# Selector broadcasts moved into the first scan pass, and a final stage whose row tiles overlap, in an eight-core Mamba and FFN kernel

## The chip, the cores and the metric

The kernel runs on the eight cores of one Trainium2 chip. Each core computes one batch element with no exchange between cores. The time of a run is the device time of the slowest core in microseconds. Each core has a TensorE (PE) for matmuls into PSUM, a VectorE (DVE), a ScalarE (ACT), a GpSimd (POOL) and a SyncE (SP). All of them run their own instructions in program order and wait for one another by semaphores. SP and POOL issue the DMAs here.

## The reference

For one batch element `x` is 2048 x 1024; `LN` is a LayerNorm over the last axis without weights.

```python
xz = LN(x) @ W_in                      # 1024 -> 2 x 2048
x, z = split(xz); x = silu(causal_conv4(x) + conv_b)
dt_in, B, C = split(x @ W_x)           # 1024, 16, 16 columns
dt = softplus(dt_in @ W_dt + b_dt);  A = -exp(A_log)
state[i,s] = exp(dt*A)[i,s]*state[i,s] + dt*B[s]*x[i]      # scan over the 2048 positions
y = (sum_s state[i,s]*C[s] + x) * silu(z)
x1 = x_in + LN(y @ W_out)
out = x1 + LN(LN(x1) @ W_ffn[idx] + b[idx])                # idx = argmax of 8
```

## The kernel before

`KB.op` records every operation with the ranges that it reads and writes (by buffer name and columns). `resolve` turns each overlap into a semaphore wait: a reader waits for the last writer of any overlapping range, a writer for the earlier readers too. DMAs on one queue that are issued before the first of them is needed share a group, and whoever needs one of them waits for the whole group. `emit` then writes each engine's operations in the order in which Python recorded them. So the order of the code is the order of each queue, and an operation that stands behind a waiting one waits with it. Each matmul that accumulates into a PSUM bank counts as a writer of that bank and waits for the matmul before it.

The stages, with the names of the code (the sequence is cut into two halves of 1024 positions):

- P1 (`emit_p1_lt`): LayerNorm of eight row tiles, transposed into `arena`. P2 (`emit_p2_ct`): 32 column tiles of `x @ W_in`, then convolution and silu, spilled to `d_xconv` and `d_sz`. For the first half both run at the start; for the second half they are laid between the scan passes of the first half.
- P3a (`emit_p3a_half`): `x @ W_x`. First 64 matmuls for B and C (L554) into 16-partition staging rows in `big_b`. Then `dt_in`, 16 groups of 16 matmuls (L598). Every position's B and C must stand on all 128 partitions for the scan: `rep_unit(which, s)` broadcasts state `s` of B (`which` 0) or C (`which` 1) by two matmuls with a 16 x 128 selector as weights (L575), each followed by a ScalarE copy to `big_a` (L586); the two PSUM banks psC and psD take turns. After each of eight column pairs of `dt_in` two units for C follow, and at the end 16 units for B: these overwrite the part of `big_a` that the `dt_in` matmuls read. In the second half `big_a` is first reloaded from `d_xconv` by 16 DMAs on SP (L541).
- P3b (`emit_p3b`): softplus of `dt` for one of 16 channel tiles (`it`). P4 (`emit_p4`): the scan pass of that tile. For each of the 16 states `s`: Exp on ScalarE (L710, two buffers), product with B (L716), scan (L723, in the second half L737), product with C (L745) into one of two leaf buffers, `L0n` for even and `L1n` for odd `s`, which are summed by pairs into `L2n` (L753), by fours (L759, L764) and into an accumulator (L769, L773). The leaf buffers lie in `big_b` at columns 17920, 18944 and 19968, 1024 columns each. The selectors lie at `SEL0` = 18432, 128 columns for each `s`, so the selectors for `s` 0 to 3 share columns with `L0n`, 4 to 11 with `L1n` and 12 to 15 with `L2n`.
- The final stage (`emit_tail`) for 16 row tiles `lt` of 128 rows: LayerNorm of the mix (`ln_ops`: eight VectorE instructions with two small ScalarE ones before the last), sum with `x` (L1010), LayerNorm, eight transposes on TensorE with ScalarE copies (L1024, L1030), 16 FFN matmuls into psC and psD (L1046), their eviction with the bias (L1053), LayerNorm, sum (L1064), store of `y` (L1069). `emit_mix(lt + 2)` is recorded behind `emit_tail(lt)`: for `lt` + 2 below 8 it is one load from `d_mix` (L975), from 8 on it is `y @ W_out` for that tile, 32 matmuls (L983) with two ScalarE evictions (L990).

Of the kernel before, what the change touches and what calls it, by code (L numbers as in the profile page):

```python
# [22 lines left out]
class KB:  # L23
# [10 lines left out]
    PSUM_KEYS = frozenset(["psA", "psB", "psC", "psD", "psE", "psT", "psU"])  # L34
# [154 lines left out]
def build_nc():  # L189
# [28 lines left out]
    with ExitStack() as es:  # L218
# [32 lines left out]
        psE = pt("psE", [128, 512], F32)  # L251
        psT = pt("psT", [128, 1024], BF16)
# [168 lines left out]
        def emit_p2_ct(h, cti, ct_order):  # L421
# [13 lines left out]
            for lc2 in range(2):  # L435
                ps, pk = next_ps()
                for dt_ in range(8):
# [6 lines left out]
                    kb.op("tensor", f_mm, r=[WI, LN1T], w=[pk])  # L444
# [91 lines left out]

        def emit_p3a_half(h):
            if h == 1:
                for ct in range(16):
# [3 lines left out]
                    kb.op("sync", f_rx, kind="dma", r=[("d_xconv", ct * 2 + 1, ct * 2 + 2)],  # L543
# [4 lines left out]
            for which in (1, 0):  # L548
                col0 = 1024 if which == 0 else 1040
                ps, pk = (psD, "psD") if which == 0 else (psC, "psC")  # L550
                for lc2 in range(2):
                    for ct in range(16):
# [6 lines left out]
                        kb.op("tensor", f_mm, r=[WX_ALL, ("big_a", 0, 16384)], w=[pk])  # L559
# [8 lines left out]
            repc = [0]  # L568
            def rep_unit(which, s):
                bb = 0 if which == 0 else 16384  # L570
                for lc2 in range(2):
                    repc[0] += 1
                    ps, pk = (psC, "psC") if repc[0] % 2 == 0 else (psD, "psD")
                    def f_mm(e, which=which, s=s, lc2=lc2, ps=ps):
                        return e.matmul(  # L575
                            ps[:, 0:512],
                            big_b[0:16, SEL0 + s * 128:SEL0 + (s + 1) * 128],
                            big_b[0:16, REP_STG[which] + lc2 * 512:REP_STG[which] + lc2 * 512 + 512],
                            start=True, stop=True)
                    kb.op("tensor", f_mm,  # L580
                          r=[("big_b", SEL0 + s * 128, SEL0 + (s + 1) * 128),
                             ("big_b", REP_STG[which] + lc2 * 512,
                              REP_STG[which] + lc2 * 512 + 512)],
                          w=[pk])
                    def f_ev(e, bb=bb, s=s, lc2=lc2, ps=ps):
                        return e.copy(  # L586
                            big_a[:, bb + s * HF + lc2 * 512:bb + s * HF + lc2 * 512 + 512],
                            ps[:, 0:512])
                    kb.op("scalar", f_ev, r=[pk],
                          w=[("big_a", bb + s * HF + lc2 * 512,  # L590
                              bb + s * HF + lc2 * 512 + 512)])
            base = 8192 if h == 0 else 0
            for dp in range(8):
                for lc2 in range(2):
                    ps, pk = next_ps()
                    for ct in range(16):
# [6 lines left out]
                        kb.op("tensor", f_mm, r=[WX_ALL, ("big_a", 0, 16384)], w=[pk])  # L603
# [7 lines left out]
                rep_unit(1, dp * 2)  # L611
                rep_unit(1, dp * 2 + 1)
            for s in range(NS):
                rep_unit(0, s)

# [82 lines left out]
        def emit_p4(half, it):  # L698
# [7 lines left out]
            for s in range(NS):  # L706
# [50 lines left out]
                if s % 4 == 3:  # L757
# [14 lines left out]
                    else:  # L772
# [3 lines left out]
                              r=[LK[0], YA], w=[YA])  # L776
            YF = ("bigf", T0, T0 + 1024)
# [134 lines left out]
        for n2 in range(2):  # L912
# [5 lines left out]
            def f_ev(e, n2=n2):  # L918
                return e.tensor_copy(
                    bigf[:, T1 + 1056 + n2 * 512:T1 + 1056 + n2 * 512 + 512], psE[:, 0:512])  # L920
            kb.op("vector", f_ev, r=["psE"],
                  w=[("bigf", T1 + 1056 + n2 * 512, T1 + 1056 + n2 * 512 + 512)])
        BEFF = ("bigf", T1 + 1056, T1 + 1056 + 1024)
# [71 lines left out]
        def emit_tail(lt):  # L995
# [137 lines left out]
```

How the kernel before makes its waits and increments, by code:

```python
                def body(eng):  # L155
                    for o in eng_ops:
                        for (s, v) in o["waits"]:
                            eng.wait_ge(sems[s], v)
                        inst = o["fn"](eng)
                        if o["marked"]:
                            s, v, inc = o["token"]
                            inst.then_inc(sems[s], inc)
                    if engname == "sync":
                        for (s, v) in final_waits:
                            eng.wait_ge(sems[s], v)
```

## Time and profile before

| | us |
|---|---|
| time, median of 3 runs (lowest, highest) | 4815.68 (4813.01, 4819.36) |
| time of the profiled execution | 4813.13 |
| its span on the slowest core (all cores 4791.5 to 4811.6) | 4811.6 |
| VectorE busy | 2964.7 |
| TensorE busy | 1741.8 |
| ScalarE busy | 1089.1 |

The span runs from the first to the last instruction of the slowest core; the time has about 1.5 us more around it. The busy sums cover stages that are limited by different engines, so each stage is read in its own stretch of the timeline.

### The profile page before, as it was taken

The page shows a single profiled execution, that of the slowest core. Times are in us where ns is not written, and L with a number is a line of the kernel's source. Part 1 is how long each engine was busy: PE and PEld are TensorE (multiplying, and loading weights), DVE is VectorE, ACT ScalarE, POOL GpSimd, SP SyncE. Part 2 cuts the span into 40 slices and gives each one's busy share as a digit, 9 for nine tenths or more (in the row PEclk, how much of TensorE's full clock was granted, in tenths as well). Part 3 has the DMA queues.
Part 4 walks back from the last instruction along what each step waited for, and adds up shares of the span by engine and source line. Part 5 has one row for each costly group of instructions (what it writes and reads, how often), then busy time and mean ns, then how long its engine had stood idle before and what let it go on. Part 6 is the DMA issues. An engine that isn't in the chain of part 4 may idle for free.

```text
span 4811.6 us, 21522 instructions; the slowest of 8 cores (4791.5 to 4811.6 us)
## 1 busy us (share of the span) xinstructions
PE 1741.8 (36%) x3461; PEld 347.6 (7%) x3461; DVE 2964.7 (62%) x3227; ACT 1089.1 (23%) x1550; POOL 183.2 (4%) x337
## 2 busy tenths in 40 slices
PE   2775870001002333444378410110332421125564
PEld 0221110000000000000011000000000000001110
DVE  3220018888888777777600488888888888354334
ACT  2220132222222222222201322222222322000000
POOL 0211000000000000000000000010100000000000
PEclk9996555555555555555555555555555555555555
DMA  2664000000000111111100110010100000310000
GB/s 57 124 130 70 0 5 13 13 22 15 20 11 20 28 27 28 29 30 27 34 30 0 18 26 13 13 31 13 29 15 16 24 9 9 96 44 27 18 27 22
DMA packets 70933, 142.42 MB, mean 30 GB/s; under 512 B 10030, under 2 KB 10158, under 8 KB 70678
## 3 DMA queue, kind: packets, MB, share of 16 engines
q0 software_dynamic: 33328, 61.13, 8.1%
q1 hardware_dynamic: 37478, 79.92, 5.0%
q8 instruction: 40, 0.66, 0.1%
q14 instruction: 87, 0.71, 0.1%
HBM read 151.80 MB, written 37.75 MB: 39 GB/s over the span
## 4 chain that ended last, share of the span: by engine, by line
DVE 53%; PE 23%; issue 11%; ACT 6%; DMA 5%; SPq 1%; DVEq 1%; ACTq 0%; POOL 0%; POOLq 0%
DVE big_b L737 12%; DVE big_b L723 12%; DVE big_b L745 6%; DVE sm L716 6%; DVE bigf L773 2%; DMA sm<-d_sz 2%; PE psE L598 2%; PE psA L598 2%; PE psB L439 2%; PE psE L439 2%; PE psA L439 2%; PE psB L598 2%; DVE big_b L759 2%; DVE big_b L764 2%; PE psC L1046 2%
## 5 line engine op out<-in xcount | busy, mean ns | idle before, releaser
L710 ACT ACTIVATE bigf<-bigf,pa 128x1024 f32<-128x1024 f32 x512 | 584.4, 1147 | 1748.1 <-DVE big_b L737 853.8
L723 DVE TENSOR_TENSOR_SCAN big_b<-bigf,sm 128x1024 bf16<-128x1024 f32 x256 | 586.6, 2292 | 129.3 <-ACT bigf L710 87.0
L737 DVE TENSOR_TENSOR_SCAN big_b<-bigf,hcol,sm 128x1024 bf16<-128x1024 f32 x256 | 601.8, 2351 | 46.9 <-DVE sm L716 43.8
L687 DVE TENSOR_TENSOR bigf<-bigf 128x512 f32<-128x512 f32 x64 | 41.3, 685 | 631.8 <-ACT bigf L681 631.8
L745 DVE TENSOR_TENSOR big_b<-big_b,big_a 128x1024 bf16<-128x1024 bf16 x512 | 351.7, 687 | 27.9 <-DVE big_b L737 0.9
L716 DVE TENSOR_TENSOR sm<-sm,big_a 128x1024 bf16<-128x1024 bf16 x512 | 350.6, 685 | 1.8 <-DVE sm L693 0.2
L409 PE MATMUL psT<-big_b 128*128 128x128 bf16 x32 | 8.5, 265 | 671.5 <-DVE big_b L402 663.1
L439 PE MATMUL psB<-arena,big_b 128*128 128x512 bf16 x344 | 168.4, 490 | 226.2 <-ACT bigf L670 107.2
L439 PE MATMUL psA<-arena,big_b 128*128 128x512 bf16 x336 | 163.8, 487 | 227.4 <-ACT bigf L670 158.3
L439 PE MATMUL psE<-arena,big_b 128*128 128x512 bf16 x344 | 168.8, 491 | 164.6 <-ACT bigf L670 106.9
L656 PE MATMUL psE<-arena,big_b 128*128 128x512 bf16 x168 | 98.8, 588 | 355.1 <-ACT bigf L670 333.2
L656 PE MATMUL psA<-arena,big_b 128*128 128x512 bf16 x168 | 98.7, 588 | 337.2 <-ACT bigf L670 315.3
L656 PE MATMUL psB<-arena,big_b 128*128 128x512 bf16 x176 | 103.5, 588 | 279.4 <-ACT bigf L670 256.4
L469 DVE COPY tails<-convh 128x3 f32<-128x3 f32 x16 | 4.0, 250 | 207.4 <-ACT convh L447 207.4
L479 DVE SCALAR_TENSOR_TENSOR convh<-convh,wcol 128x1024 f32<-128x1024 f32 x96 | 123.4, 1285 | 10.0
L773 DVE TENSOR_TENSOR bigf<-bigf,big_b 128x1024 f32<-128x1024 f32 x96 | 117.6, 1225 | 11.0 <-DVE big_b L764 1.4
L960 ACT ACTIVATE statn<-statn,cpool 128x1 f32<-128x1 f32 x48 | 14.2, 295 | 485.2 <-DVE statn L956 485.2
L1024 PE MATMUL psT<-big_b 128*128 128x128 bf16 x64 | 17.0, 265 | 274.7 <-DVE big_b L1015 257.7
L693 DVE TENSOR_TENSOR sm<-bigf,sm 128x1024 bf16<-128x1024 f32 x32 | 39.2, 1225 | 120.1 <-DMA sm<-d_sz 119.8
L598 PE MATMUL psA<-big_a,big_b 128*128 128x512 bf16 x176 | 103.2, 586 | 24.6
L598 PE MATMUL psE<-big_a,big_b 128*128 128x512 bf16 x176 | 103.2, 586 | 24.6
L838 PE MATMUL psC<-big_b,arena 128*128 128x512 bf16 x128 | 75.1, 587 | 80.0 <-ACT big_b L846 62.1
(167 smaller groups left out, 2604.5 us busy)
## 6 DMA issues: line engine op xcount, KB each, us to landing
big_b<-w_in POOLq DMA_DIRECT2D x64, 256.0 KB, 4.3
sm<-ffn_w POOLq DMA_DIRECT2D x64, 256.0 KB, 5.6
convh<-x SPq DMA_DIRECT2D x16, 512.0 KB, 3.6
big_b<-w_dt POOLq DMA_DIRECT2D x32, 256.0 KB, 4.1
sm<-d_xconv SPq DMA_DIRECT2D x32, 256.0 KB, 3.5
sm<-d_sz SPq DMA_DIRECT2D x32, 256.0 KB, 3.9
d_yg<-big_b SPq DMA_DIRECT2D x32, 256.0 KB, 2.5
bigf<-x SPq DMA_DIRECT2D x16, 512.0 KB, 4.2
```

Source lines behind the costliest of these rows:

```text
L439: return e.matmul(ps[:, 0:512], big_b[:, rbase + lane * 1024 + dt_ * 128:rbase + lane * 1024 + dt_ * 128 + 128], arena[:, dt_ * 1024 + lc2 ...
L479: return e.scalar_tensor_tensor(convh[:, 1027:1027 + 1024], convh[:, k:k + 1024], wcol[:, ct * 4 + k:ct * 4 + k + 1], convh[:, 1027:1027 + ...
L598: return e.matmul(ps[:, 0:512], big_b[:, ct * 1056 + dp * 128:ct * 1056 + dp * 128 + 128], big_a[:, ct * 1024 + lc2 * 512:ct * 1024 + lc2 ...
L656: return e.matmul(ps[:, 0:512], big_b[:, WDTn + par * 1024 + dp * 128:WDTn + par * 1024 + dp * 128 + 128], arena[:, base_h + dp * 1024 + l ...
L710: return e.activation(bigf[:, T1 + sp * 1024:T1 + (sp + 1) * 1024], bigf[:, DTB:DTB + 1024], AF.Exp, scale=pa[:, it * 16 + s:it * 16 + s + 1])
L716: return e.tensor_mul(sm[:, 6144:7168], sm[:, par * 1024:(par + 1) * 1024], big_a[:, s * HF:(s + 1) * HF])
L723: return e.tensor_tensor_scan(big_b[:, HLn:HLn + 1024], bigf[:, T1 + sp * 1024:T1 + (sp + 1) * 1024], sm[:, 6144:7168], 0.0, ALU.mult, ALU ...
L737: return e.tensor_tensor_scan(big_b[:, HLn:HLn + 1024], bigf[:, T1 + sp * 1024:T1 + (sp + 1) * 1024], sm[:, 6144:7168], hcol[:, ic:ic + 1] ...
L745: return e.tensor_mul(big_b[:, leaf:leaf + 1024], big_b[:, HLn:HLn + 1024], big_a[:, 16384 + s * HF:16384 + (s + 1) * HF])
L759: return e.tensor_add(big_b[:, L0n:L0n + 1024], big_b[:, L0n:L0n + 1024], big_b[:, L1n:L1n + 1024])
L764: return e.tensor_add(big_b[:, L0n:L0n + 1024], big_b[:, L2n:L2n + 1024], big_b[:, L0n:L0n + 1024])
L773: kb.op("vector", lambda e: e.tensor_add(bigf[:, T2:T2 + 1024], bigf[:, T2:T2 + 1024], big_b[:, L0n:L0n + 1024]), r=[LK[0], YA], w=[YA])
```

## The change

1. P2 and P3a matmuls declare only the columns of `arena` or `big_a` that they read, where they had declared the whole buffer.
2. In the second half the 16 reloads of `big_a` alternate between SP and POOL.
3. `rep_unit` moves out of `emit_p3a_half`, its text unchanged. P3a no longer broadcasts between the `dt_in` groups. Behind the last group stands P3b of the first channel tile, then the units for `s` = 0 and 1, and in the first scan pass of each half (`lead_reps`) the units for state `s` + 2 behind the step of state `s`.
4. `emit_tail` is cut in two: `emit_tail_a` goes as far as the FFN matmuls, `emit_tail_b` from their eviction to the store. `emit_tail_a(lt + 1)` is recorded before `emit_tail_b(lt)`. Row tiles of even and odd `lt` get their own buffers, and odd ones the PSUM banks psE and a new psV. The bias moves to `convh`.

```diff
@@ emit_p2_ct
-                    kb.op("tensor", f_mm, r=[WI, LN1T], w=[pk])
+                    kb.op("tensor", f_mm,
+                          r=[WI, ("arena", dt_ * 1024 + lc2 * 512,
+                                  dt_ * 1024 + lc2 * 512 + 512)], w=[pk])
@@ emit_p3a_half
-                    kb.op("sync", f_rx, kind="dma", r=[("d_xconv", ct * 2 + 1, ct * 2 + 2)],
+                    kb.op("sync" if ct % 2 == 0 else "gpsimd", f_rx, kind="dma",
+                          r=[("d_xconv", ct * 2 + 1, ct * 2 + 2)],
                           w=[("big_a", ct * 1024, (ct + 1) * 1024)])
...
-                        kb.op("tensor", f_mm, r=[WX_ALL, ("big_a", 0, 16384)], w=[pk])
+                        kb.op("tensor", f_mm,
+                              r=[WX_ALL, ("big_a", ct * 1024 + lc2 * 512,
+                                          ct * 1024 + lc2 * 512 + 512)], w=[pk])
...
-                rep_unit(1, dp * 2)
-                rep_unit(1, dp * 2 + 1)
-            for s in range(NS):
+            emit_p3b(h, 0, do_loads=False)
+            for s in (0, 1):
                 rep_unit(0, s)
+                rep_unit(1, s)
@@ emit_p4
+                if lead_reps and s + 2 < NS:
+                    rep_unit(0, s + 2)
+                    rep_unit(1, s + 2)
@@ both halves
-        emit_p3b(0, 0, do_loads=False)
         for it in range(NT):
-            emit_p4(0, it)
+            emit_p4(0, it, lead_reps=(it == 0))
@@ final stage
-        def emit_tail(lt):
-            mb = T2 + (lt % 2) * 1024
+        def emit_tail_a(lt):
+            p = lt % 2
+            mb = T2 + p * 1024
+            xs = p * 1024
+            x2s = 2048 + p * 1024
+            sqs = 6180 + p * 1024
+            l2s = 16384 if p == 0 else 25088
+            l2t = 17408 if p == 0 else 26112
...
+                if p == 0:
+                    ps, pk = (psC, "psC") if n2 == 0 else (psD, "psD")
+                else:
+                    ps, pk = (psE, "psE") if n2 == 0 else (psV, "psV")
...
+        emit_tail_a(0)
         for lt in range(NT):
-            emit_tail(lt)
+            if lt + 1 < NT:
+                emit_tail_a(lt + 1)
+            emit_tail_b(lt)
             if lt + 2 < NT:
                 emit_mix(lt + 2)
```

Behind the last `dt_in` group of the first half ScalarE had the copies of the broadcasts (L586), the softplus of the first channel tile (L665 to L681) and the 16 Exps of its scan pass (L710) in a row:

```order
L586 CAST big_a<-psD 128x512
L586 CAST big_a<-psC 128x512
L665 ACTIVATE bigf<-psA,bdtcol 128x512
L670 ACTIVATE bigf<-psA,bdtcol 128x512
L675 ACTIVATE bigf<-bigf 128x512
L681 ACTIVATE bigf<-bigf,cpool 128x512
L665 ACTIVATE bigf<-psB,bdtcol 128x512
L670 ACTIVATE bigf<-psB,bdtcol 128x512
L675 ACTIVATE bigf<-bigf 128x512
L681 ACTIVATE bigf<-bigf,cpool 128x512
L710 ACTIVATE bigf<-bigf,pa 128x1024 x16
```

Now the copies (L559 in the changed file) stand behind the softplus (its last row is L691), eight before the first Exp (L720) and four between each Exp and the next:

```order
L685 ACTIVATE bigf<-bigf 128x512
L691 ACTIVATE bigf<-bigf,cpool 128x512
L559 CAST big_a<-psD 128x512
L559 CAST big_a<-psC 128x512
L559 CAST big_a<-psD 128x512
L559 CAST big_a<-psC 128x512
L559 CAST big_a<-psD 128x512
L559 CAST big_a<-psC 128x512
L559 CAST big_a<-psD 128x512
L559 CAST big_a<-psC 128x512
L720 ACTIVATE bigf<-bigf,pa 128x1024
L559 CAST big_a<-psD 128x512
```

The copies moved from before the softplus to between the Exps. On TensorE the broadcast matmuls (L548 in the changed file) of the first scan pass follow one another with these waits; the first two rows are the last of state 1, then come four for state 2 and the first four for state 3:

```order
L548 MATMUL psD<-big_b 128x512 [waits scalar]
L548 MATMUL psC<-big_b 128x512 [waits scalar]
L548 MATMUL psD<-big_b 128x512 [waits scalar,vector]
L548 MATMUL psC<-big_b 128x512 [waits scalar]
L548 MATMUL psD<-big_b 128x512 [waits scalar]
L548 MATMUL psC<-big_b 128x512 [waits scalar]
L548 MATMUL psD<-big_b 128x512 [waits scalar]
L548 MATMUL psC<-big_b 128x512 [waits scalar]
L548 MATMUL psD<-big_b 128x512 [waits scalar]
L548 MATMUL psC<-big_b 128x512 [waits scalar]
```

The wait for `vector` on the third row is the selector's: its columns are those of a leaf that VectorE writes in the step before. Such a wait stands at the first matmul for the states 2, 4, 5, 7, 9, 11, 12 and 15. The leaf's values take the selector's place in these columns, so from state 2 on the broadcasts of the changed kernel multiply by what the leaf left there.

In the final stage VectorE had, from the output of the second LayerNorm of tile 0 (L1015) on, the two evictions, the third LayerNorm and the sum of the same tile:

```order
L1015 TENSOR_SCALAR big_b<-bigf,statn 128x1024
L1053 TENSOR_TENSOR bigf<-psC,bigf 128x512
L1053 TENSOR_TENSOR bigf<-psD,bigf 128x512
L934 TENSOR_REDUCE statn<-bigf 128x1
L937 TENSOR_TENSOR bigf<-bigf 128x1024
L941 TENSOR_REDUCE statn<-bigf 128x1
L944 TENSOR_SCALAR statn<-statn 128x1
```

Now the first LayerNorm of tile 1 stands there (its instructions L945 to L967, its output L1021), and then its sum with `x` (L1028):

```order
L1034 TENSOR_SCALAR big_b<-bigf,statn 128x1024
L945 TENSOR_REDUCE statn<-bigf 128x1
L948 TENSOR_TENSOR bigf<-bigf 128x1024
L952 TENSOR_REDUCE statn<-bigf 128x1
L955 TENSOR_SCALAR statn<-statn 128x1
L959 TENSOR_SCALAR statn<-statn 128x1
L963 TENSOR_TENSOR statn<-statn 128x1
L967 TENSOR_TENSOR statn<-statn 128x1
L1021 TENSOR_SCALAR bigf<-bigf,statn 128x1024
L1028 TENSOR_TENSOR bigf<-bigf 128x1024
```

The first two LayerNorms of tile `lt` + 1 moved between the second LayerNorm of tile `lt` and its evictions. On TensorE, the transposes and FFN matmuls of tile `lt` + 1 now stand before the mix matmuls of tile `lt` + 2, where those of tile `lt` did.

## Rows read from the trace of the kernel before

**Rows 1.** The page's chain that ended last, by engine.
```profile
DVE 53%; PE 23%; issue 11%; ACT 6%; DMA 5%; SPq 1%; DVEq 1%; ACTq 0%; POOL 0%; POOLq 0%
```

**Rows 2.** Timeline of P3a, first half: start us, us, engine, line, what [idle before].
```profile
616.89 0.60 PE L575 MATMUL psD<-big_b 16*128 16x512 bf16 x1
...
617.58 0.59 ACT L586 CAST big_a<-psD 128x512 bf16<-128x512 f32 x1
...
618.98 0.59 ACT L586 CAST big_a<-psD 128x512 bf16<-128x512 f32 x1 [0.33 <-PE psD L575]
...
619.31 0.61 PE L598 MATMUL psE<-big_a,big_b 128*128 128x512 bf16 x1
...
667.15 0.58 PE L598 MATMUL psE<-big_a,big_b 128*128 128x512 bf16 x1
...
692.49 2.81 PE L656 MATMUL psA<-arena,big_b 128*128 128x512 bf16 x4
```

**Rows 3.** Timeline of the first softplus and the first scan steps.
```profile
699.87 1.28 ACT L675 ACT_TABLE_LOAD   x1
...
706.17 0.72 ACT L681 ACTIVATE bigf<-bigf,cpool 128x512 f32<-128x512 f32 x1
...
709.92 2.29 DVE L723 TENSOR_TENSOR_SCAN big_b<-bigf,sm 128x1024 bf16<-128x1024 f32 x1
...
712.48 0.69 DVE L745 TENSOR_TENSOR big_b<-big_b,big_a 128x1024 bf16<-128x1024 bf16 x1
...
713.95 2.29 DVE L723 TENSOR_TENSOR_SCAN big_b<-bigf,sm 128x1024 bf16<-128x1024 f32 x1 [0.17 <-DVE sm L716]
...
794.05 1.23 DVE L693 TENSOR_TENSOR sm<-bigf,sm 128x1024 bf16<-128x1024 f32 x1 [3.86 <-DMA sm<-d_sz]
```

**Rows 4.** Timeline of ScalarE near the end of the last scan pass.
```profile
4076.07 1.15 ACT L710 ACTIVATE bigf<-bigf,pa 128x1024 f32<-128x1024 f32 x1 [2.77 <-DVE big_b L737]
4077.12 0.57 ACT L846 CAST big_b<-psC 128x512 bf16<-128x512 f32 x1
```

**Rows 5.** Timeline of the reload before P3a of the second half.
```profile
2399.28 9.04 SPq L541 DMA_DIRECT2D big_a<-d_xconv  x16
...
2416.16 1.31 PE L554 MATMUL psC<-big_a,big_b 128*16 128x512 bf16 x2 [18.08 <-DMA big_a<-d_xconv]
```

**Rows 6.** Windows: length, busy PE PEld DVE ACT POOL, PEclk, DMA share, GB/s.
```profile
467.00:560.00 93.00, 75.09 (x133) 13.26 (x132) 0.00 (x0) 10.96 (x20) 0.00 (x0) 0.50 0.00 0
2399.00:2416.00 17.00, 0.00 (x0) 0.00 (x0) 0.00 (x0) 0.00 (x0) 0.00 (x0) 0.50 0.94 288
```

**Rows 7.** Timeline of the final stage, row tile 1.
```profile
4164.57 0.34 SPq L1069 DMA_DIRECT2D y<-bigf  x1
...
4167.51 1.23 DVE L937 TENSOR_TENSOR bigf<-bigf 128x1024 f32<-128x1024 f32 x1 [1.88 <-DMA y<-bigf]
...
4179.86 0.27 PE L1024 MATMUL psT<-big_b 128*128 128x128 bf16 x1 [23.86 <-DVE big_b L1015]
...
4183.09 2.05 PE L1046 MATMUL psC<-sm,big_b 128*128 128x512 bf16 x3 [0.50 <-ACT big_b L1030]
...
4194.48 0.69 DVE L1053 TENSOR_TENSOR bigf<-psD,bigf 128x512 f32<-128x512 f32 x1 [4.87 <-PE psD L1046]
...
4202.60 0.34 SPq L1069 DMA_DIRECT2D y<-bigf  x1
```

**Rows 8.** Timeline of the first mix (tile 8), and the last store.
```profile
4384.82 2.10 PE L983 MATMUL psA<-big_b,big_a 128*128 128x512 bf16 x3
4385.13 0.69 DVE L1053 TENSOR_TENSOR bigf<-psD,bigf 128x512 f32<-128x512 f32 x1 [4.87 <-PE psD L1046]
...
4407.97 0.59 ACT L990 COPY bigf<-psB 128x512 f32<-128x512 f32 x1 [10.84 <-PE psB L983]
...
4808.42 0.34 SPq L1069 DMA_DIRECT2D y<-bigf  x1
```

**Rows 9.** Timeline of P2, first half: eight matmuls of one group.
```profile
126.36 4.05 PE L439 MATMUL psA<-arena,big_b 128*128 128x512 bf16 x8
```

More of the change, by code:

```diff
@@ L535, in build_nc, with rep_unit, f_mm, f_ev @@
         SEL0 = 18432
+        repc = [0]
+        def rep_unit(which, s):
+            bb = 0 if which == 0 else 16384
+            for lc2 in range(2):
+                repc[0] += 1
+                ps, pk = (psC, "psC") if repc[0] % 2 == 0 else (psD, "psD")
+                def f_mm(e, which=which, s=s, lc2=lc2, ps=ps):
+                    return e.matmul(
+                        ps[:, 0:512],
+                        big_b[0:16, SEL0 + s * 128:SEL0 + (s + 1) * 128],
+                        big_b[0:16, REP_STG[which] + lc2 * 512:REP_STG[which] + lc2 * 512 + 512],
+                        start=True, stop=True)
+                kb.op("tensor", f_mm,
+                      r=[("big_b", SEL0 + s * 128, SEL0 + (s + 1) * 128),
+                         ("big_b", REP_STG[which] + lc2 * 512,
+                          REP_STG[which] + lc2 * 512 + 512)],
+                      w=[pk])
+                def f_ev(e, bb=bb, s=s, lc2=lc2, ps=ps):
+                    return e.copy(
+                        big_a[:, bb + s * HF + lc2 * 512:bb + s * HF + lc2 * 512 + 512],
+                        ps[:, 0:512])
+                kb.op("scalar", f_ev, r=[pk],
+                      w=[("big_a", bb + s * HF + lc2 * 512,
+                          bb + s * HF + lc2 * 512 + 512)])
         def emit_p3a_half(h):
@@ L567, in emit_p3a_half @@
             emit_p3b_loads(h, 0)
[L568 to L591, printed above, removed]
             base = 8192 if h == 0 else 0
@@ L1051, in emit_tail, with emit_tail_b, f_ev @@
                     kb.op("tensor", f_mm, r=[LN2T, rhs_k], w=[pk])
-                def f_ev(e, n2=n2, ps=ps):
+        def emit_tail_b(lt):
+            p = lt % 2
+            xs = p * 1024
+            x2s = 2048 + p * 1024
+            sqs = 6180 + p * 1024
+            sb0 = (lt % 4) * 32
+            X2 = ("bigf", x2s, x2s + 1024)
+            for n2 in range(2):
+                if p == 0:
+                    ps, pk = (psC, "psC") if n2 == 0 else (psD, "psD")
+                else:
+                    ps, pk = (psE, "psE") if n2 == 0 else (psV, "psV")
+                def f_ev(e, n2=n2, ps=ps, xs=xs):
                     return e.tensor_add(
-                        bigf[:, T3 + n2 * 512:T3 + n2 * 512 + 512], ps[:, 0:512],
-                        bigf[:, T1 + 1056 + n2 * 512:T1 + 1056 + n2 * 512 + 512])
+                        bigf[:, xs + n2 * 512:xs + n2 * 512 + 512], ps[:, 0:512],
+                        convh[:, n2 * 512:n2 * 512 + 512])
                 kb.op("vector", f_ev, r=[pk, BEFF],
-                      w=[("bigf", T3 + n2 * 512, T3 + n2 * 512 + 512)])
-            ln_ops(T3, lambda e, sb0=sb0: e.tensor_scalar(bigf[:, T1:T1 + 1024],
-                                                 bigf[:, T3:T3 + 1024],
+                      w=[("bigf", xs + n2 * 512, xs + n2 * 512 + 512)])
+            ln_ops(xs, lambda e, sb0=sb0, xs=xs, sqs=sqs: e.tensor_scalar(
+                                                 bigf[:, sqs:sqs + 1024],
+                                                 bigf[:, xs:xs + 1024],
                                                  statn[:, sb0 + 18:sb0 + 19],
```

86 lines of the change are left out of this document (46 added, 40 removed).

## The prediction

> **What bounds the kernel now.** I read the chain of waits first: 53% of it is VectorE, 23% TensorE, 11% the queues' own issue [rows 1]. VectorE's share is the scan, which the change leaves as it is, except for the first pass of each half. So the question is what TensorE's and the issue shares are made of in the stages that change, and I went through the timeline there.
>
> P3a is TensorE alone: VectorE has nothing to do until the first softplus. One round of two `dt_in` groups is broken by four broadcast matmuls: from the first of them to the next `dt_in` matmul 2.42 us pass (616.89 to 619.31), and behind the last `dt_in` matmul (667.15, 0.58 long) the rest of the broadcasts hold up the softplus matmuls until 692.49 [rows 2]. The reader is to see that copies set this pace: a copy starts 0.69 us after its matmul, and psD comes round every 1.40 us (617.58, 618.98).
>
> The reload before the second half's P3a keeps TensorE idle from 2399.28 to 2416.16 [rows 5].
>
> The final stage is one serial chain for each row tile, here tile 1: 15.29 us from the store before to the first transpose (two LayerNorms, 1.88 of it a wait for that store), 3.23 us of transposes, 11.39 us of FFN until the second eviction, 8.12 us to its own store; 38.03 in all [rows 7]. From tile 8 on a mix is added: 23.74 us from its first matmul to the end of its second copy (4384.82 to 4407.97 and 0.59) [rows 8].
>
> **The change part by part.** Finer ranges: in P2 the transposes and copies of the last tile precede the matmuls on the same queues, in P3a a wait for one DMA is a wait for its group, so waiting for less brings almost nothing: 0, covered by the queues' order.
>
> Broadcasts, for each half. Removed: seven pauses of 2.42 us (16.9; the eighth belongs to what follows) and 692.49 − 667.73 = 24.8 us at the end. Given back at once: the softplus matmuls now need the last `dt_in` copy, 0.59 us and two hand-overs, 0.9 together. The softplus starts 40.8 us earlier [rows 2].
>
> Eight copies now stand on ScalarE between the end of the softplus (706.17 + 0.72 = 706.89) and the first Exp: three turns of 1.40 and two copies of 0.59 are 5.4 us, the Exp 1.15 [rows 4], a hand-over 0.1. The first scan starts 6.6 us after 706.89, where it started 3.0 after (709.92): 3.6 us lost [rows 3].
>
> Then the new wait. Six times (units 2, 5, 7, 9, 11, 15) a broadcast waits for the leaf or pair sum that VectorE has just recorded before it; unit 4's and unit 12's waits are for older writes, long done. Behind that matmul stand the copies on ScalarE, and behind these the Exp for which VectorE's next scan waits. The trace of before has no such wait. By its pieces, from the start of the leaf: leaf 0.69, hand-over 0.15, matmul to copy 0.69, four copies 1.40 + 2 x 0.59 = 2.58, Exp 1.15, hand-over 0.1: 5.4 us [rows 2 to 4]. Without it the next scan starts 1.47 us after the leaf (712.48 to 713.95) [rows 3], 2.2 where a pair sum stands between (0.69 more), 3.6 where three sums do. So unit 2 costs 3.9, unit 15, which waits for the pair sum, 3.9, units 7 and 11 3.2 each, units 5 and 9 1.8 each: 17.8. The other eight units find their selector free; four copies and an Exp are 3.7 us, and a scan step is at least 3.9 (1.47 and a scan of 2.29 with a hand-over): hidden. Bounds: nothing at all if the leaf is early, and 14 x 5.4 = 76 if every unit ran serially and nothing covered it. I take 17.8, since the queue order says which six.
>
> The second channel tile's softplus matmuls now come behind unit 15. Their cover is VectorE's wait for `d_sz` (3.86 before 794.05) [rows 3] and the two last scan steps; I count 0, and up to 4 if that cover is short.
>
> Each half: 40.8 − 3.6 − 17.8 = 19.4. Both, the second built like the first: **38.8**.
>
> Reload: SP issues eight instead of 16, and GpSimd's eight stand behind no spill but that of the last column tile, so most land before 2399. 16 took 16.9 us; half of the bytes with the softplus and selector loads beside them should take about 10. **6.7**; bounds 0 and 8.4 (half) [rows 5]. In that stretch the DMA engines are 0.94 busy at 288 GB/s [rows 6]. The Trainium skill, "Trainium Kernel Development and Optimization", Key Constraints, says that the queues of SP, ScalarE and GpSimd run on the same 16 DMA engines and that issuing from several only saves issue time; the 0.94 agrees. By that rule alone this term would be 0 and the sum 4702. What I count is the earlier start.
>
> Final stage, from 4164.57 to 4808.42 before. Tile 0 ends as before: the LayerNorms of tile 1 (13.5 us: 15.29 − 1.88, without the wait for the store, and 0.1) fit beside the 14.6 us of tile 0's transposes and FFN. While mixes are loads, VectorE sets the pace: 15.14 to the end of the second LayerNorm (the store's wait stays, since tile `lt` + 1 writes the buffer of the store of `lt` − 1, which has just been issued), one eviction 0.8, then 8.12 from the second to the store: 24.06 where there was 38.0. FFN (14.6) lies beside 24 us of VectorE, and x's load beside the first LayerNorm. Store 5 is at 4164.6 + 5 x 24.06 = 4284.9; tile 7's first transpose at 4300.2; the mix of tile 8 stands behind tile 7's FFN, first matmul 3.23 + 11.39 − 0.31 later (4385.13 − 4384.82) [rows 8], 4314.5; done at 4338.3.
>
> From here each queue's order closes a ring: mix, 0.1, LayerNorms 13.5, transposes 3.23, FFN 11.08, next mix 23.74: 51.6 us. Before, this stretch went at (4808.42 − 38.0 − 4164.57 − 6 x 38.1) / 8 = 47.1; so the overlap loses 4.5 us for each tile here, as the mix no longer lies beside the LayerNorms. Seven rings (51.65 each) end at 4699.8 with the mix of tile 15; then 13.5 + 3.2 + 11.4 + 8.1: last store at 4736.1. **72.3** [rows 7, 8]. VectorE's second part of the tile before (8.9) lies beside transposes, FFN and mix; without that cover it would cost 7 x 8.9 = 62.
>
> Sum: 38.8 + 6.7 + 72.3 = 117.8. The profiled execution took 4813.13 (2.5 under the median of the runs shown): **4695**.
>
> **The rivals.**
> 1. The selector wait costs nothing: 35.6 less, 4659. Against it, the order has copies between leaf and Exp.
> 2. The second part of each tile is not hidden in the mix stretch: 62 more, 4757. For it: one VectorE queue; against it: 38 us in which VectorE would otherwise stand idle in each ring.
> 3. Slower than before: ScalarE's queue bounds the whole first pass. If all 14 units ran serially (5.4) and copy and Exp needed different tables, two loads of 1.28 [rows 3] would come on top: 8.0 x 14 x 2 = 224 where 35.6 is counted, 4883. It decides from 5.5 us for each unit on ((117.8 + 35.6) / 28). Against it: a cast follows an Exp without a load [rows 4]. The serial units alone, without table loads, would give 4810: the change then does not do what it says, its broadcasts merely stand elsewhere.
> 4. TensorE's clock rises. P3a runs at a granted clock of 0.50, so 1.2 GHz, with 75 of 93 us busy [rows 6]; a matmul there takes 0.73 us, in P2 eight took 4.05 [rows 9], 0.51. At that level 320 matmuls in each P3a and 48 in each of eight rings would save 0.22 x (640 + 384) = 225: 4470. The Trainium skill, "TensorE: Matmul & The Clock Gate", Part 1, says that sustained activity releases the throttle; the 0.50 over that busy stretch does not agree. Each matmul of a group waits for the one before, in the changed kernel too.
>
> **How the numbers follow.** The forecast has 0.78, with its own range 4676 to 4718 (the selector wait half or one and a half times, the reload's bounds, 10 us in the final stage). Rival 1 has 0.08, rival 2 0.06, rival 3 0.02, its serial form 0.03, rival 4 0.03. The range is 4656 to 4730: it takes in rival 1 and leaves out the others. About 0.2% (some 10 us) is what a measurement can tell here. Faster: 0.78 + 0.08 + 0.06 + 0.03 = 0.95; the same 0.03 (the serial form); slower 0.02.
>
> **What would show it.** The softplus of the first half starting at about 652; six gaps before scans in the first pass of 2 to 4 us, and none in the second; the reload ending near 2409 less the shift; stores 24 us apart up to tile 5 or 6 and 51 to 52 from tile 8. Wrong if stores in the mix stretch come closer than 47 or further than 60 apart, if the first pass has gaps at all steps, or if the granted clock leaves 0.50 after P2.

## The result, and the profile after

The changed kernel takes 4692.74 us, median of 8 runs (4689.93 to 4695.69), against 4817.02 of 8 runs before (4813.01 to 4822.85): ratio 0.9741, 95% interval 0.9731 to 0.9752. The profiled execution took 4693.03 us with a span of 4691.4 on its slowest core, core 4, the core that the rows of before come from too. The span is 120.2 shorter than that of before (4811.6).

The chain of waits by engine has barely moved [rows 1]: VectorE's share is one point higher, TensorE's two lower.

```profile
DVE 54%; PE 21%; issue 11%; DMA 6%; ACT 6%; DVEq 1%; SPq 1%; POOL 0%; ACTq 0%; POOLq 0%
```

So I cut the span at the same events in both traces (core 4, us from the span's start; the store of y(15) stands in one row with that of y(14), which begins at 4674.01 and is 14.80 long, so it starts 0.34 ahead of that row's end):

```
event                                   before     after    shift  step
last convolution copy of P2             379.38    384.21    +4.83  +4.83
first B/C matmul, first half            419.26    424.89    +5.63  +0.80
first softplus matmul                   692.49    656.45   -36.04 -41.67
first scan                              709.92    677.21   -32.71  +3.33
first scan of the second channel tile   806.08    788.76   -17.32 +15.39
reload: SP's first issue               2399.28   2377.64   -21.64  -4.32
first B/C matmul, second half          2416.16   2390.18   -25.98  -4.34
first scan, second half                2707.31   2642.71   -64.60 -38.62
first scan of the second channel tile  2795.77   2745.64   -50.13 +14.47
store of y(0)                          4164.57   4116.42   -48.15  +1.98
store of y(15)                         4808.42   4688.47  -119.95 -71.80
```

**First half, P3a to the first scan.** The timeline that answers to [rows 2 and 3]: start, duration, engine, line, what, idle time before and what ended it.

```profile
424.89 0.59 PE L584 MATMUL psC<-big_a,big_b 128*16 128x512 bf16 x1 [30.84 <-DMA big_b<-sel]
...
655.04 0.58 PE L606 MATMUL psE<-big_a,big_b 128*128 128x512 bf16 x1
...
656.45 0.58 PE L666 MATMUL psA<-arena,big_b 128*128 128x512 bf16 x1 [0.82 <-ACT arena L615]
...
675.89 1.15 ACT L720 ACTIVATE bigf<-bigf,pa 128x1024 f32<-128x1024 f32 x1
677.21 2.29 DVE L733 TENSOR_TENSOR_SCAN big_b<-bigf,sm 128x1024 bf16<-128x1024 f32 x1 [3.47 <-ACT bigf L720]
```

No broadcast stands between the `dt_in` groups any more, and the softplus matmuls begin 1.41 us after the start of the last `dt_in` matmul.

**The first scan pass.** Unit 2 first, link by link, then the other scans of the pass that waited over 0.3 us:

```profile
679.78 0.69 DVE L755 TENSOR_TENSOR big_b<-big_b,big_a 128x1024 bf16<-128x1024 bf16 x1
...
680.62 0.58 PE L548 MATMUL psD<-big_b 16*128 16x512 bf16 x1 [5.30 <-DVE big_b L755]
...
681.29 0.58 ACT L559 CAST big_a<-psD 128x512 bf16<-128x512 f32 x1 [4.25 <-PE psD L548]
...
683.66 1.15 ACT L720 ACTIVATE bigf<-bigf,pa 128x1024 f32<-128x1024 f32 x1
...
684.91 2.29 DVE L733 TENSOR_TENSOR_SCAN big_b<-bigf,sm 128x1024 bf16<-128x1024 f32 x1 [3.84 <-ACT bigf L720]
...
701.26 2.29 DVE L733 TENSOR_TENSOR_SCAN big_b<-bigf,sm 128x1024 bf16<-128x1024 f32 x1 [1.45 <-ACT bigf L720]
...
712.86 2.29 DVE L733 TENSOR_TENSOR_SCAN big_b<-bigf,sm 128x1024 bf16<-128x1024 f32 x1 [3.04 <-ACT bigf L720]
...
724.45 2.29 DVE L733 TENSOR_TENSOR_SCAN big_b<-bigf,sm 128x1024 bf16<-128x1024 f32 x1 [0.92 <-ACT bigf L720]
...
736.05 2.29 DVE L733 TENSOR_TENSOR_SCAN big_b<-bigf,sm 128x1024 bf16<-128x1024 f32 x1 [3.05 <-ACT bigf L720]
...
759.29 2.29 DVE L733 TENSOR_TENSOR_SCAN big_b<-bigf,sm 128x1024 bf16<-128x1024 f32 x1 [3.84 <-ACT bigf L720]
```

The six gaps stand at the six units that the prediction named (2, 5, 7, 9, 11, 15). They add up to 16.14; less 0.17 of hand-over each, 15.1. The bracket names ScalarE's Exp, which is only the last link: the first is the broadcast matmul at 680.62, which VectorE's leaf released.

**The reload** [rows 5]: GpSimd's issues, then SP's, and the first matmul.

```profile
2342.65 4.38 POOL L570 DMA_DIRECT2D big_a<-d_xconv  x7
2375.91 0.54 POOL L570 DMA_DIRECT2D big_a<-d_xconv  x1 [28.89 <-DMA d_xconv<-big_b]
```
```profile
2377.64 4.29 SPq L570 DMA_DIRECT2D big_a<-d_xconv  x8
...
2390.18 0.59 PE L584 MATMUL psC<-big_a,big_b 128*16 128x512 bf16 x1 [13.73 <-DMA big_a<-d_xconv]
```

Seven transfers were done long before, yet 12.54 us still pass from SP's first issue to the first matmul, where 16.88 did. Over the eight cores the mean goes from 15.66 to 13.08 (12.47 to 14.35). The window of that stretch, with the columns of [rows 6]:

```profile
2377.00:2390.00 13.00, 0.00 (x0) 0.00 (x0) 0.00 (x0) 0.14 (x1) 1.04 (x2) 0.50 1.00 274
```

The DMA share reads 1.00: the DMA engines were busy all through it.

**The final stage** [rows 7, 8]: stores on SP, the second step (the square) of a first LayerNorm on VectorE, and the first mix.

```profile
4116.42 0.34 SPq L1107 DMA_DIRECT2D y<-bigf  x1
...
4140.74 0.34 SPq L1107 DMA_DIRECT2D y<-bigf  x1
...
4260.05 0.34 SPq L1107 DMA_DIRECT2D y<-bigf  x1
...
4311.73 0.34 SPq L1107 DMA_DIRECT2D y<-bigf  x1
```
```profile
4143.73 1.22 DVE L948 TENSOR_TENSOR bigf<-bigf 128x1024 f32<-128x1024 f32 x1 [1.94 <-DMA y<-bigf]
...
4265.88 0.63 PE L994 MATMUL psA<-big_b,big_a 128*128 128x512 bf16 x1
...
4289.03 0.59 ACT L1001 COPY bigf<-psB 128x512 f32<-128x512 f32 x1 [10.84 <-PE psB L994]
4289.71 1.22 DVE L945 TENSOR_REDUCE statn<-bigf 128x1 f32<-128x1024 f32 x1 [29.75 <-ACT bigf L1001]
...
4303.26 0.26 PE L1044 MATMUL psT<-big_b 128*128 128x128 bf16 x1 [14.32 <-DVE big_b L1034]
```

Stores are 23.94 apart from y(0) to y(6), then 51.7 from y(6) on. In the mix stretch the ring is plain: VectorE is idle 29.75 until the mix is copied, then TensorE 14.32 until the LayerNorms are done.

### The profile page after: what moved, and what is told of

It reads as the page before. It is cut to its first block, busy times and chain, and to the rows that moved or that the text cites. A ratio compares the mean times of both kernels' runs of the same rounds, so it can differ in the third digit from the quotient of the medians.

```text
span 4691.4 us, 21620 instructions; the slowest of 8 cores (4677.2 to 4691.4 us)
## 1 busy us (share of the span) xinstructions
PE 1741.4 (37%) x3461; PEld 350.0 (7%) x3461; DVE 2962.5 (63%) x3227; ACT 1085.7 (23%) x1550; POOL 186.7 (4%) x345
## 4 chain that ended last, share of the span: by engine, by line
DVE 54%; PE 21%; issue 11%; DMA 6%; ACT 6%; DVEq 1%; SPq 1%; POOL 0%; ACTq 0%; POOLq 0%
DVE big_b L747 12%; DVE big_b L733 12%; DVE big_b L755 6%; DVE sm L726 6%; DVE bigf L783 2%; DMA sm<-d_sz 2%; PE psB L440 2%; PE psA L606 2%; PE psE L606 2%; PE psE L440 2%; PE psB L606 2%; PE psA L440 2%; DVE big_b L769 2%; DVE big_b L774 2%; PE psB L994 2%
## 5 line engine op out<-in xcount | busy, mean ns | idle before, releaser
L720 ACT ACTIVATE bigf<-bigf,pa 128x1024 f32<-128x1024 f32 x512 | 584.4, 1147 | 1636.8 <-DVE big_b L747 804.7
L410 PE MATMUL psT<-big_b 128*128 128x128 bf16 x32 | 8.5, 265 | 598.9 <-DVE big_b L403 590.5
L945 DVE TENSOR_REDUCE statn<-bigf 128x1 f32<-128x1024 f32 x48 | 58.5, 1219 | 241.5 <-ACT bigf L1001 238.2
L606 PE MATMUL psB<-big_a,big_b 128*128 128x512 bf16 x160 | 93.8, 586 | 22.5 <-PE psB L606 6.8
```

What stands on the lines that cost most here:

```text
L606: return e.matmul(ps[:, 0:512], big_b[:, ct * 1056 + dp * 128:ct * 1056 + dp * 128 + 128], big_a[:, ct * 1024 + lc2 * 512:ct * 1024 + lc2 ...
L720: return e.activation(bigf[:, T1 + sp * 1024:T1 + (sp + 1) * 1024], bigf[:, DTB:DTB + 1024], AF.Exp, scale=pa[:, it * 16 + s:it * 16 + s + 1])
```

## The experiments

Every ratio is against the kernel before, run beside it on the same chip. Differences in us from the changed kernel compare medians of runs that were not taken side by side, where the kernel before itself took 4814.62 to 4822.14, so they are good to some 7 us; where a smaller difference matters, it is read from the stages of the traces.

**1. The selector apart.** The selector gets columns that no leaf writes.

```
-        SEL0 = 18432
+        SEL0 = 25088
```

> The changed kernel with one number changed: the selector lies in 2048 columns of its own, so the broadcasts from state 2 on read the selector again and no longer the columns that the leaves have overwritten. Theory (the wait of the broadcast for the leaf or the pair sum costs the first pass of each half its time): the six gaps before scans of 0.9 to 3.8 us in each first pass go, all but the 0.17 of a hand-over: 15.1 in the first half and 14.9 in the second, so 30 less than the changed kernel, 4663. Rival (the four copies in front of each Exp on ScalarE cost it, whatever their matmuls wait for): the gaps stay, 4693.

Measured: 4728.69, ratio 0.9805 (0.9786 to 0.9823): 36 slower than the changed kernel, so neither number held. The mechanism did. From first scan to first scan of the second tile, mean of eight cores, the pass takes 96.51 and 91.15, where the changed kernel takes 111.70 and 103.01 and the kernel before 96.38 and 87.51: 15.2 of the 15.3 lost in the first half come back, 11.9 of the 15.5 in the second. The loss is elsewhere: tiles 8 to 15 of the first half go at 123 a tile instead of 115.5. There P2 of the second half runs, and TensorE now waits for each weight load:

```profile
1904.16 2.06 PE L440 MATMUL psB<-arena,big_b 128*128 128x512 bf16 x3 [4.96 <-DMA big_b<-w_in]
...
1919.62 1.32 PE L440 MATMUL psA<-arena,big_b 128*128 128x512 bf16 x2 [4.18 <-DMA big_b<-w_in]
```

The load for the first of these was issued 4.4 us ahead (at 1899.80), as if the ring of two had one buffer. Experiment 9 follows this up.

**2. The final stage alone.** The kernel before with part 4 of the change only; its core is:

```
-            emit_tail(lt)
+            if lt + 1 < NT:
+                emit_tail_a(lt + 1)
+            emit_tail_b(lt)
```

> The kernel before with the final stage alone split in two parts. Theory: the final stage gains what the prediction gave it, 72.3, and nothing of it hangs on the other edits: 4817 less 72, 4745; stores 24 us apart, then 51.7. Rival (the earlier start of the stage changes what it gains): off by more than 5.

Measured: 4752.44, ratio 0.9849 (0.9826 to 0.9871), so 73 less with 62 to 84 in the interval. The total is 7 above 4745, but the kernel before beside it is 5 above the 4817 that 4745 was counted from. The stores are 23.9 apart up to y(6), then 51.8; on the mean of the cores y(0) to y(15) takes 573.1, where the kernel before takes 643.9 and the changed kernel 572.1. The term stands by itself.

**3. The broadcasts alone.**

```
-                rep_unit(1, dp * 2)
-                rep_unit(1, dp * 2 + 1)
...
+                if lead_reps and s + 2 < NS:
+                    rep_unit(0, s + 2)
+                    rep_unit(1, s + 2)
```

> The kernel before with the broadcasts moved into the first scan pass and nothing else: reload on SP alone, coarse ranges, the old final stage. By the prediction's term 38.8 less than before, 4778. By the trace of the changed kernel (softplus 41.7 earlier and 3.3 given back in the first half; 38.6 net in the second; 15 lost in each first pass) 47 less, 4770. Rival (part of this was the finer ranges in P3a): nearer to 4778 or above, with the softplus matmuls coming less than 41 us earlier.

Measured: 4772.68, ratio 0.9898 (0.9879 to 0.9917): 49 less, 40 to 58. By the total, 38.8 is just outside. The stages decide it (mean of eight cores, which lie within 2.1 of each other):

```
                                       before  changed  broadcasts alone
first B/C to first softplus matmul     273.42   231.56   231.56
that to the first scan                  17.23    20.76    20.76
first pass, first half                  96.38   111.70   111.71
first B/C matmul to first scan, half 2 291.14   252.54   252.54
first pass, second half                 87.51   103.01   102.74
```

All of the gain in these stages is the broadcasts' own; the finer ranges have no part in it. The stages give 46.1. The rest of the 49 lies in the passes behind: from the second tile's first scan to SP's first reload issue this kernel takes 1590.8, the changed kernel 1590.7 and the kernel before 1593.8 (mean of the cores; the slowest core here, 1592.3, is below the fastest there, 1592.8), so 3 us more belong to the broadcasts. Why these passes got shorter was not followed up.

**4. Separate square buffers.** The first two LayerNorms use one square buffer always, the third and the store the other.

```
 in emit_tail_a:
-            sqs = 6180 + p * 1024
+            sqs = 6180
 in emit_tail_b:
-            sqs = 6180 + p * 1024
+            sqs = 6180 + 1024
```

> The changed kernel; in the final stage the first two LayerNorms use one square buffer always, the third and the store of y the other always, so that no square waits for a store that has just been issued. Theory: the six waits of tiles 2 to 7 for that store (one of 2.44, five of 1.94 to 1.97) go, 11.6 with 0.1 left of each: 4681, stores 22.0 us apart in the load stretch; in the mix stretch nothing, since the LayerNorm waits for the mix there. Rival (x's load, which stands behind the store on SP's queue, is late next): the period stays at 23.9, 4693.

Measured: 4684.08, ratio 0.9713 (0.9697 to 0.9729), 8.7 under the changed kernel by the medians. The store's wait is gone and the period falls to 21.9, 131.6 from y(0) to y(6) where it was 143.6. From y(0) to y(15) it is 11.3 less on the mean of the cores (560.8 for 572.1), near the theory's 11.6:

```profile
4119.12 0.34 SPq L1107 DMA_DIRECT2D y<-bigf  x1
4119.56 1.10 SPq L1015 DMA_DIRECT2D bigf<-x  x1
4140.91 0.34 SPq L1107 DMA_DIRECT2D y<-bigf  x1
```

**5. The mix ahead.** The mix matmuls are recorded before the LayerNorms, their copies (`part=1`) between LayerNorms and transposes.

```
...
+            if ahead:
+                emit_mix(lt + 2, part=0)
             if lt + 1 < NT:
-                emit_tail_a(lt + 1)
+                emit_tail_a(lt + 1, (lambda lt=lt: emit_mix(lt + 2, part=1)) if ahead else None)
             emit_tail_b(lt)
...
```

> The changed kernel; in the mix stretch the matmuls of mix lt + 2 are recorded ahead of the LayerNorms of tile lt + 1 and its two copies behind them, so that the mix lies ahead of the FFN on TensorE's queue and the LayerNorms run beside it. Theory (the order of the queues closes a serial ring of 51.7): TensorE sets the pace, mix 23.7, transposes 3.2 and FFN 11.4, so 38.4 for each tile; the first mix starts behind FFN 6 instead of FFN 7; last store 116 earlier, 4577. Rival (the mix cannot be hidden: ScalarE's or VectorE's queue still strings it with a part of the LayerNorms as in the kernel before): 47 a tile, 4660.

Measured: 4585.00, ratio 0.9517 (0.9503 to 0.9532), 108 under the changed kernel, near the theory's 4577 and far from the rival's 4660. In the mix stretch the intervals between stores alternate between 35.0 and 41.1, 38.1 on the mean. The transposes now come right behind the mix: the last step of the second LayerNorm waits for its last matmul, and the transposes for that step:

```profile
4302.87 0.59 ACT L1005 COPY bigf<-psB 128x512 f32<-128x512 f32 x1 [10.84 <-PE psB L996]
4303.02 0.81 DVE L1038 TENSOR_SCALAR big_b<-bigf,statn 128x1024 bf16<-128x1024 f32 x1 [17.44 <-PE psB L996]
...
4303.99 0.26 PE L1050 MATMUL psT<-big_b 128*128 128x128 bf16 x1 [1.21 <-DVE big_b L1038]
```

TensorE's wait before the transposes falls from 14.32 to 1.21: the ring was the order of the queues.

**6. Alternating banks in P3a.**

```
-                for lc2 in range(2):
-                    ps, pk = next_ps()
-                    for ct in range(16):
+                pp = [next_ps(), next_ps()]
+                for ct in range(16):
+                    for lc2 in range(2):
+                        ps, pk = pp[lc2]
...
```

> The changed kernel; in P3a the two dt_in groups of a pair alternate matmul by matmul between their two banks, where one group of 16 followed the other. Theory (a matmul waits for the one before it in its bank; this wait, not the engine, makes the 0.734 us pace): with the wait covered, a matmul takes about 0.42, the pitch between matmuls to two banks in the first columns of P2 (107.14 to 107.57, 108.03 to 108.42): 256 x 0.31 = 80 less in each half, 4533. Rival (denser work also lifts the granted clock above 0.50 in P3a): a pitch of 0.22, 131 in each half, 4430. Second rival (the pace is the engine's own): no change, 4693.

Measured: 4462.90, ratio 0.9269 (0.9257 to 0.9282): 230 less than the changed kernel. The rival with the risen clock was nearer (4430) than the theory without it (4533). On the mean of the cores P3a gets shorter by 111.6 in the first half and 113.7 in the second. TensorE's first alternating matmuls on the slowest core, 3, and windows (length, busy PE PEld DVE ACT POOL, granted clock, DMA share, GB/s):

```profile
471.19 0.63 PE L607 MATMUL psA<-big_a,big_b 128*128 128x512 bf16 x1
471.62 0.63 PE L607 MATMUL psE<-big_a,big_b 128*128 128x512 bf16 x1
...
472.90 0.51 PE L607 MATMUL psA<-big_a,big_b 128*128 128x512 bf16 x1
473.26 0.38 PE L607 MATMUL psE<-big_a,big_b 128*128 128x512 bf16 x1
473.56 0.38 PE L607 MATMUL psA<-big_a,big_b 128*128 128x512 bf16 x1
473.78 0.38 PE L607 MATMUL psE<-big_a,big_b 128*128 128x512 bf16 x1
```
```profile
416.00:468.00 52.00, 36.22 (x63) 5.36 (x63) 0.00 (x0) 1.73 (x3) 0.00 (x0) 0.50 0.13 27
...
480.00:500.00 20.00, 19.34 (x75) 6.98 (x73) 0.00 (x0) 2.20 (x5) 0.00 (x0) 1.00 0.00 1
```

At first a matmul starts every 0.43 us, against 0.734 in the changed kernel: that is the wait for the matmul before in the same bank, taken away. From 473 on the pitch is 0.26, and the granted clock reads 1.00 (2.4 GHz) for the rest of P3a. The B/C matmuls ahead, which still wait for each other, ran at 0.50 (1.2 GHz). So the chained waits cost twice here: taking them away also let the clock rise. They do not keep it low everywhere: in P2 groups of eight that wait in the same way ran at 1.00, eight in 4.05 us ([rows 9]; the window from 154 in the last section reads 1.00).

**7. The reload on SP alone.**

```
-                    kb.op("sync" if ct % 2 == 0 else "gpsimd", f_rx, kind="dma",
+                    kb.op("sync", f_rx, kind="dma",
```

> The changed kernel with all 16 reloads of the second half on SP. By the prediction's term 6.7 more, 4699.4; by the trace of the changed kernel (12.54 from SP's first issue to the first matmul, where it was 16.88) 4.3 more, 4697. Rival (the same 16 DMA engines move the same bytes, so only the time of issue is saved and that is hidden): no change, 4693.

Measured: 4692.94, ratio 0.9746 (0.9732 to 0.9759): the same as the changed kernel. In the trace, SP's first issue to the first matmul takes 15.52 on the mean of the cores, 13.08 in the changed kernel. So the split brings the first matmul 2.4 us closer to SP's first issue, which the total cannot tell from nothing.

**8. The finer ranges alone.**

```
-                    kb.op("tensor", f_mm, r=[WI, LN1T], w=[pk])
+                    kb.op("tensor", f_mm,
+                          r=[WI, ("arena", dt_ * 1024 + lc2 * 512,
+                                  dt_ * 1024 + lc2 * 512 + 512)], w=[pk])
...
```

> The kernel before with the finer ranges of P2 and P3a alone. Theory: no change, 4817; the first P2 copy comes about 1 us earlier on the mean of the cores, and the 4.8 us by which core 4 of the changed kernel ended P2 later was the clock of that core in that execution. Rival (the finer ranges let P2 run into its weight loads, and the clock falls there): 4 to 5 us more, 4821.

Measured: 4818.62 of 11 runs, ratio 1.0 (0.9991 to 1.0009). The first copy of P2 comes at 100.2 on the mean of the cores (101.4 before). The last comes between 371.3 and 393.5, mean 382.6; before it was 373.4 to 386.8, mean 378.3, and in the changed kernel 372.9 to 384.2, mean 377.9. Cores of one program differ by more than the kernels do.

**9. The selector apart, in two writes.**

```
-        SEL0 = 18432
+        SEL0 = 25088
...
-                  w=[("big_b", SEL0, SEL0 + 2048)])
+                  w=[("big_b", SEL0, SEL0 + 1024),
+                     ("big_b", SEL0 + 1024, SEL0 + 2048)])
```

> The selector in columns of its own, as in the kernel with one number changed, but its load is recorded as two writes of 1024 columns. There, the first passes lost their gaps (96.5 and 91.2 from first scan to first scan, where the changed kernel has 111.7 and 103.0), and tiles 8 to 15 of the first half went at 123 a tile instead of 115.5. Theory (the planner kept the one wide write of the selector beside the two halves of the W_in ring that lie in it, and so made the load of either half wait for the matmuls of both): with two writes the ring works as two buffers again, tiles 8 to 15 go at 115.5, and 15.2 and 11.9 remain as gain: 4693 less 27, 4666. Rival (the gaps come back elsewhere in the pass, so the selector's wait was only in front of another one): no gain, 4693, or 4729 if the place itself slows the ring.

Measured: 4672.42, ratio 0.9694 (0.9678 to 0.9711), 20 under the changed kernel by the medians. The rows answer to the theory: tiles 8 to 15 go at 115.5 to 116.3 a tile, and the first passes of core 3 take 96.6 and 91.8. The planner drops an entry only when a later write covers all of it; the one wide write stayed and collected the readers of both buffers.

In the second half some 4 of the 15.5 us do not come back (91.5 on the mean of the cores, 87.5 in the kernel before). On core 3 no scan of that pass waits over 0.3 us any more, but VectorE then waits 9.37 us for the second tile's `d_sz` load, where the changed kernel has 5.09: a part of what the gaps had cost stands there now. And the 3 us of the passes behind (experiment 3) are gone again: 1593.4 on the mean of the cores. So the stages give some 24 of the theory's 27.

```profile
2729.91 1.23 DVE L704 TENSOR_TENSOR sm<-bigf,sm 128x1024 bf16<-128x1024 f32 x1 [9.37 <-DMA sm<-d_sz]
```

**10. Four edits together** (4, 5, 6 and 9).

> The four edits that gained, together on the changed kernel: selector apart (two writes), mix matmuls ahead of the LayerNorms, separate square buffers, alternating banks in P3a. Theory (they act in separate stages): 4463 less 108, 9 and 27, 4319. Rival (two of them buy the same time): above 4335.

Measured: 4324.49, ratio 0.8975 (0.8962 to 0.8988). They add up to the 4319 that was expected within 6 us.

**11. Alternating banks in P2, mix and FFN too**, by the loop exchange of experiment 6.

> The four edits, and alternating banks also in P2, in the mix and in the FFN of the final stage. Theory (the wait for the matmul before in the same bank is TensorE's pace there too): in the final stage mix 13.6, transposes 3.2, FFN 6.8, 23.6 a tile instead of 38.1, 116 less over eight tiles; in P2 of the first half between 0 and 125 less (64 groups of eight, 1.95 each, as far as the weight loads follow), some 60, and as much again of the waits of tiles 8 to 15 in the first half's pass: 4319 less 230, about 4090. Rival (the granted clock stays at 0.50 and VectorE or the weight loads already bound P2): 4319 less 116, 4203.

Measured: 4188.35, ratio 0.8700 (0.8685 to 0.8716), the best version; 136 less than the one before, nearer to the rival in time, though not in its condition: the granted clock did not stay at 0.50 (0.79 on the mean from 4000 to 4170). The stores are 21.9 apart all through the final stage, VectorE's pace, as in experiment 4:

```profile
4108.97 0.34 SPq L1122 DMA_DIRECT2D y<-bigf  x1
4130.89 0.34 SPq L1122 DMA_DIRECT2D y<-bigf  x1
```

P2 of the first half gained nothing: first to last copy 279.7 (101.74 to 381.43), 276.9 before. From 102 to 381 TensorE now waits 46.6 us for loads of FFN weights, whose matmuls stand between those of P2 (who waited, total, times, longest):

```profile
PE psC L328 <- DMA sm<-ffn_w: 46.6, 31, 3.3
```

In the kernel before it was 0.8 us on core 4. The mean granted clock of the stretch is 0.79, where it was 1.00. On the other cores the wait is 34 to 53 us, 0.5 to 3.8 before. So TensorE waits for loads here; an edit that takes them out of the way was not tried, and what bounds P2 is not shown.

## Why the prediction was right

4695 was predicted for the profiled execution and 4693.03 came. The mechanism of the two large terms was right; that the sum was right to 2 us is in part luck, since errors of its terms met. Up to the last store, core 4 gained 47.1 by the broadcasts (38.8 predicted), 4.3 by the reload (6.7), 71.8 in the final stage (72.3) and 2.3 in the passes between (0), and lost 5.6 before P3a (0): 119.95 for 117.8.

- **Finer ranges, 0.** Right (experiment 8). On core 4 P2 ended 4.83 later, which no edit explains: the cores scatter by 11 to 22 us there in the kernel before, the changed one and that of experiment 8.
- **Broadcasts, 38.8.** The mechanism was right, the size too low: 23.0 for the first half (41.86 − 3.53 − 15.32, mean of the cores), 23.1 for the second (38.60 − 15.50), 46.1 in all. The pauses were worth 1.1 more than 40.8; the eight copies cost 3.53 where 3.6 was said. What was mis-sized most is the selector wait: 17.8 predicted, 15.3 and 15.5 measured, 15.1 by its six gaps in the first half. Unit by unit, less the hand-over: 3.67 for units 2 and 15 (3.9 predicted), 2.9 for 7 and 11 (3.2), 1.28 and 0.75 for 5 and 9 (1.8 each). The chain from leaf to scan takes 5.13, from 679.78 to 684.91, not 5.4. (As a sign, all six gaps were to be 2 to 4 us; two are smaller.) For the second half the prediction copied the first's 40.8 − 3.6, and 38.6 came.
- **Second tile's softplus, 0.** Right for the changed kernel: its first scans show only what the gaps explain. With the gaps gone, VectorE waits some 4 us longer for `d_sz` there in the second half (experiment 9).
- **Reload, 6.7.** Too high. On core 4 it was 4.34, on the mean of the cores 2.6, and in the total nothing that could be told (experiment 7). The step that failed is "should take about 10" (16.9 less 10 would be 6.9, where the sum has 6.7): it took 12.54. The stretch from 2377 to 2390 holds eight reloads, GpSimd's last, the selector and four loads for the softplus, and the DMA engines moved 274 GB/s in it where they moved 288 before [rows 6]. The Trainium skill, "Trainium Kernel Development and Optimization", Key Constraints, says that several issuing queues share the 16 DMA engines and save issue time alone; the trace agrees for the eight on SP (DMA share 1.00). What is left is the seven transfers that were issued 35 us ahead.
- **Final stage, 72.3.** Right: 71.8, with 23.94 and 51.7 for 24.06 and 51.65, y(0) as before (36.65 from its first LayerNorm to its store in both), and the ring shown by experiment 5. The store's wait was as stated too; it is worth 11.3 by the stage and 8.7 by the medians (experiment 4).
- The rest of the passes gave 4.3 and took 2.0 on this core, between the second tile and the next stage; the prediction has no term for it. Of the 4.3, some 3 us come with the broadcasts alone (experiment 3). The 2.0 is within the scatter of the cores, 1360.9 to 1373.3 in the kernel before.

**The rivals.** A free selector wait (4659) was wrong; experiment 9 comes near it (4672) by taking the wait away. That the second part of each tile would not be hidden was wrong: VectorE idles 29.75 in each ring. ScalarE's queue bounds six units only. The clock did not rise in the changed kernel, as the prediction said, and for its reason: each matmul waited for the one before. Taking that wait away raised it in P3a (experiment 6). That its 230 us lie so near the 225 of rival 4 is chance: of the 225, 0.22 x 640 = 141 were P3a's and 84 the final stage's, which stayed at 0.50 and at 572.0 from y(0) to y(15) in experiment 6, while P3a gave 225, the wait's part and the clock's together. The Trainium skill, "TensorE: Matmul & The Clock Gate", Part 1, says that sustained activity releases the throttle. The chained P3a at 0.50 had seemed to speak against it; the alternating P3a at 1.00 agrees.

## What to carry to other kernels

Work that is moved off a waiting engine must not read what the covering engine writes: name for each moved instruction what it now waits for, and look at the columns that it shares. A pipelined stage is as fast as its queues' order allows, so write down the ring (who stands behind whom) before counting overlap. Where an accumulating matmul waits for its predecessor, try alternating two banks first: in P3a it was worth more than the whole change. In P2 it gave nothing.

## What had not been expected of the hardware

In P2 the granted clock falls within a stage that is never idle for long. On core 4 of the changed kernel, TensorE waited 1.11 and 0.64 us for two loads, and soon after ran at the lower level for over 22 us (the rows on TensorE, then windows with the columns of experiment 6):

```profile
96.07 0.58 PE L440 MATMUL psB<-arena,big_b 128*128 128x512 bf16 x1
...
96.80 0.58 PE L440 MATMUL psB<-arena,big_b 128*128 128x512 bf16 x1
...
127.47 0.38 PE L328 MATMUL psC<-sm,big_b 128*128 128x512 bf16 x1 [1.11 <-DMA sm<-ffn_w]
...
128.71 0.38 PE L440 MATMUL psB<-arena,big_b 128*128 128x512 bf16 x1 [0.64 <-DMA big_b<-w_in]
...
131.08 0.58 PE L440 MATMUL psB<-arena,big_b 128*128 128x512 bf16 x1
```
```profile
96.00:109.00 13.00, 10.90 (x23) 2.22 (x22) 0.77 (x2) 1.61 (x4) 0.78 (x2) 1.00 0.01 2
109.00:127.00 18.00, 13.12 (x39) 3.48 (x37) 4.36 (x5) 4.68 (x6) 4.06 (x9) 1.00 0.88 142
131.00:153.00 22.00, 18.32 (x35) 3.78 (x35) 1.00 (x1) 4.59 (x7) 1.79 (x4) 0.50 0.47 92
154.00:180.00 26.00, 19.59 (x59) 5.53 (x58) 8.88 (x9) 4.55 (x6) 4.36 (x8) 1.00 0.67 121
```

This core lost the 4.8 us there: against core 4 of the kernel before, its convolution copies come 4.5 us earlier just ahead of this stretch (126.02 for 130.50) and 4.7 later behind it (166.81 for 162.07), and the difference stays between 4.5 and 4.9 to the last. Such a fall between 100 and 200 us stands on cores 4, 5 and 7 of the changed kernel and on cores 3 and 6 of the kernel before, so no edit of the change is needed for it. Why it comes on some cores was not tried.

The first of the windows shows how the clock column can mislead. From 96 to 109 it reads 1.00, yet matmuls of one bank start 0.73 us apart there (96.07, 96.80), as at the lower level. The column also reads 1.00 from 0 to 20, where TensorE is busy for 0.16 us: the trace has no clock record of this core before one that begins at 109.5, and from 109.63 on the pitch is 0.53. So the 1.00 ahead of it is no measurement, and the pitch of the matmuls is the better witness.
